# Reordering the issue of loads, splits, evictions and head steps in a three-stage attention and expert kernel

**Trace summary.** How to read it: one execution, slowest core, us unless ns; L and a number is a source line. 1 busy time by engine, 2 the same in 40 slices (tenths; PEclk the granted TensorE clock), 3 DMA queues, 4 the chain that set the end, 5 groups by cost and what they waited for, 6 DMA issues and landing times.

```text
span 440.7 us, 12179 instructions
## 1 busy us (share of the span) xinstructions
PE 420.1 (95%) x5284; PEld 337.6 (77%) x5284; DVE 239.5 (54%) x466; ACT 156.2 (35%) x228; POOL 199.2 (45%) x191
## 2 busy tenths in 40 slices
PE   4999999999999998999999999999999999999892
PEld 2877888888888787788877887878878888777682
DVE  2685744635546567714346347266054666668386
ACT  4543252433333322434113311323665556630000
POOL 3646047554530336276003343000998777735720
PEclk9999999999999999999999999999999999999997
DMA  7932005020000002040201301104577778644753
GB/s 263 400 158 91 6 1 194 4 97 3 3 3 1 3 4 97 4 155 16 84 0 72 120 1 49 49 1 150 185 262 239 264 263 269 209 145 125 203 184 103
DMA packets 15884, 49.36 MB, mean 112 GB/s; under 512 B 2480, under 2 KB 2896, under 8 KB 13136
## 3 DMA queue, kind: packets, MB, share of 16 engines
q1 hardware_dynamic: 12368, 38.02, 24.2%
q0 software_dynamic: 2880, 9.44, 6.8%
q10 hardware_dynamic: 576, 1.05, 0.7%
HBM read 39.06 MB, written 9.44 MB: 110 GB/s over the span
## 4 chain that ended last, share of the span: by engine, by line
PE 80%; DVE 6%; POOL 4%; issue 4%; DMA 4%; ACT 1%; SPq 0%; POOLq 0%; DVEq 0%
PE bank L415 21%; PE bank L417 20%; PE bank L416 20%; PE bank L506 4%; POOL w_lo L1148 3%; DMA b_exp<-b_experts_dram 3%; PE bank L532 3%; PE bank L461 2%; PE bank L588 2%; PE bank L566 2%; PE bank L515 1%; PE bank L604 1%; DVE x L1759 1%; PE bank L471 1%; PE bank L474 1%
## 5 line engine op out<-in xcount | busy, mean ns | idle before, releaser
L1148 POOL TENSOR_TENSOR w_lo<-w_stage,w_hi 128x512 fp32r<-128x512 f32 x48 | 62.2, 1329 | 17.7 <-ACT w_hi L872 17.7
L415 PE MATMUL bank<-xt_hi,w_hi 128*128 128x512 f32 x160 | 66.8, 417 | 0.5 <-issue 0.5
L417 PE MATMUL bank<-xt_hi,w_lo 128*128 128x512 f32 x160 | 62.7, 392 | 0.0
L416 PE MATMUL bank<-xt_lo,w_hi 128*128 128x512 f32 x160 | 62.4, 390 | 0.0
L1176 POOL TENSOR_TENSOR p_rows<-p_rows,row_inv 128x512 f32<-128x512 f32 x16 | 16.7, 1046 | 76.1 <-DVE row_inv L1428 76.1
L900 ACT ACTIVATE q_t<-bank,bias_col 128x512 f32<-128x512 f32 x24 | 16.5, 688 | 72.6 <-PE bank L417 72.6
L415 PE MATMUL bank<-w_hi,xt_hi 128*128 128x512 f32 x96 | 39.0, 406 | 1.3 <-DVE xt_lo L1331 1.3
L1275 POOL DMA_INDIRECT g_rows<-xn_rows_dram,row_token x20 | 20.7, 1033 | 40.7 <-DVE row_token L1709 31.8
L417 PE MATMUL bank<-w_hi,xt_lo 128*128 128x512 f32 x96 | 37.5, 391 | 0.0
L416 PE MATMUL bank<-w_lo,xt_hi 128*128 128x512 f32 x96 | 37.5, 390 | 0.0
L415 PEld LDWEIGHTS bank<-xt_hi,w_hi 128*128 128x128 f32 x160 | 30.1, 188 | 7.8 <-issue 2.3
(11 more groups left out here) (193 smaller groups left out, 902.5 us busy)
## 6 DMA issues: line engine op xcount, KB each, us to landing
w_stage<-weights_dram SPq DMA_DIRECT2D x9, 1024.0 KB, 4.9
y_rows_dram<-y_rows SPq DMA_DIRECT2D x20, 256.0 KB, 3.7
w_stage<-w_experts_dram SPq DMA_DIRECT2D x4, 1024.0 KB, 5.5
e_stage<-w_experts_dram SPq DMA_DIRECT2D x4, 1024.0 KB, 5.3
c_stage<-ctx_tail_dram SPq DMA_DIRECT2D x3, 1024.0 KB, 5.3
x<-x_in_dram SPq DMA_DIRECT2D x2, 1024.0 KB, 13.2
xn_rows_dram<-xn SPq DMA_DIRECT2D x8, 256.0 KB, 2.1
b_exp<-b_experts_dram SPq DMA_DIRECT2D x8, 256.0 KB, 5.8
```

Source lines behind the costliest of these rows:

```text
L415: pe.matmul(out, l_hi(c), r_hi(c), start=(c == 0), stop=False)
L416: pe.matmul(out, l_hi(c), r_lo(c), start=False, stop=False)
L417: mm = pe.matmul(out, l_lo(c), r_hi(c), start=False, stop=(c == KC - 1))
L1148: ins = pool.tensor_tensor(w_lo[:, k, c, :], stage[:, c, :], w_hi[:, k, c, :].bitcast(F32), ALU.subtract)
```

**Timings so far.**

- median of 3 runs: 442.79 us (441.54 to 443.29)
- the profiled execution: 442.46 us, its span 440.7 us
- busy TensorE matmul / weight load: 420.1 us (95%) / 337.6 us (77%)
- busy VectorE / ScalarE / GpSimd: 239.5 (54%) / 156.2 (35%) / 199.2 us (45%)
- mean granted TensorE clock: 0.994 of full speed
- chain that ended last: PE 80%, DVE 6%, POOL 4%, issue 4%, DMA 4%, ACT 1%

**Computes.**

```python
x = x + cross_attention(layernorm(x), ctx, ctx, mask, ...)   # 16 heads of 32, keys of a 257 long context
x = x + self_attention(layernorm(x), ...)                    # one head of 512
x = x + ffn(layernorm(x), ...)

def ffn(x, W_qkv, b_qkv, W_gate, b_gate, W_experts, b_experts):
    q, k, v = split(x @ W_qkv + b_qkv)                        # 16 heads of 32
    attn_out = softmax(q @ k.T / sqrt(32)) @ v
    top_g, top_i = top_k(softmax(x @ W_gate + b_gate), 2)
    combine = sum(one_hot(top_i, 8) * top_g[..., None], axis=2)
    expert_out = einsum("bsd,edf->bsef", x, W_experts) + b_experts
    return attn_out + einsum("bsef,bse->bsf", expert_out, combine)
```

**Modification.** No operation is added or taken away, but for one small split in two. Moved are:

- SyncE: the bias row of an expert is loaded when the tile before its predecessor rank's first is out, ahead of the weight; the weight of the rank four further is loaded two tiles later than before, and the value weight with it.
- GpSimd: two of the first four gathers stand behind the low split of the first expert's weight. In the first stage, the inverse deviation of tiles 4 to 7 is worked out in two pairs.
- VectorE: in the last steps of the cross attention the low part of a turned tile is taken out ahead of the step's softmax; in the last stage one softmax sum stands ahead of the first two gathered tiles.
- The head steps stand at tiles 0, 3, 6, 9, 12, 15, 18 and no longer at 2, 5, 8, 11, 14, 16, 18, and ScalarE and TensorE take head 0 (and ScalarE the keys of head 1) earlier.
- TensorE: the head outputs of tile 6 stand inside the value product of tile 7, behind its first chunk, and no longer behind it.

```diff
--- before.py
+++ after.py
@@ -50,7 +50,7 @@
 CAPACITY = 3 * P
 ROUTED_END = START[1:]
 DENSE_END = [NT * (r + 1) for r in range(E)]
-HEADS_AT = {2: 1, 5: 2, 8: 3, 11: 4, 14: 5, 16: 6, 18: 7}
+HEADS_AT = {0: 1, 3: 2, 6: 3, 9: 4, 12: 5, 15: 6, 18: 7}
 ADDED_AT = {3: (0, 1), 4: (2,), 5: (3, 4), 6: (5,), 7: (6, 7)}
 FAR = 2 * NR * P
 
@@ -391,11 +391,10 @@
                 for i in range(NR):
                     sp.wait_ge(sem["y_ev"], i + 1)
                     sp.dma_start(y_rows_d[i * P:(i + 1) * P, :], y_rows[:, i % 4, :]).then_inc(sem[f"y_out{i % 4}"], 16)
-                    r = RANK_OF[i]
-                    if i == START[r] and r + 4 <= E:
-                        load_w(W_AT["ex", 4] + r)
-                    if i == START[r] and 1 <= r < E - 1:
-                        load_expert_bias(r + 1, ROUTED_END)
+                    if i + 1 in START[1:E - 1]:
+                        load_expert_bias(START.index(i + 1) + 1, ROUTED_END)
+                    if i - 2 in START[:E - 3]:
+                        load_w(W_AT["ex", 4] + START.index(i - 2))
             with sp.Else():
                 for e in range(4, E + 1):
                     load_w(W_AT["ex", 0] + e)
@@ -615,9 +614,14 @@
                             pe.wait_ge(sem["v_ev"], t - 3)
                         out = bank[t % 4][:]
                         ts = slice(t * P, (t + 1) * P)
-                        three_passes(out, lambda c: xt_hi[:, c, ts], lambda c: xt_lo[:, c, ts],
-                                     lambda c: w_hi[:, k, c, :], lambda c: w_lo[:, k, c, :]).then_inc(sem["n_mm"], 1)
-                    if t >= 1:
+                        for c in range(KC):
+                            pe.matmul(out, xt_hi[:, c, ts], w_hi[:, k, c, :], start=(c == 0), stop=False)
+                            pe.matmul(out, xt_hi[:, c, ts], w_lo[:, k, c, :], start=False, stop=False)
+                            mm = pe.matmul(out, xt_lo[:, c, ts], w_hi[:, k, c, :], start=False, stop=(c == KC - 1))
+                            if c == 0 and t == NT - 1:
+                                head_outputs(t - 1)
+                        mm.then_inc(sem["n_mm"], 1)
+                    if 1 <= t < NT - 1 or t == NT:
                         head_outputs(t - 1)
 
             def later_stages():
@@ -705,14 +709,14 @@
                 features(("fk", 0, 3))
                 features(("fk", 1, 0))
                 features(("fk", 1, 1))
+                self_heads(0)
                 features(("fk", 1, 2))
-                self_heads(0)
                 routed_turn(0)
                 routed_turn(1)
                 features(("fk", 1, 3))
@@ -1064,12 +1068,13 @@
             out_t(("fk", 0, 2), 5, k_t)
             split_w(("ex", 0))
             out_t(("fk", 0, 3), 5, k_t)
-            out_t(("fk", 1, 0), 5, k_t)
 
             def block_keys(t):
 
                 out_of_bank(act, ("fk", t // 4, KC - 1))
-                if t >= 2:
+                if t == 1:
+                    act.wait_ge(sem["share_done"], 1)
+                elif t >= 2:
                     act.wait_ge(sem["f_mm"], t - 1)
                 for h in range(HG):
                     ins = act.activation(k_bd[t % 2][:, :, :, h * S:(h + 1) * S],
@@ -1091,12 +1096,14 @@
 
             act.wait_ge(sem["place_mm"], 1)
             block_keys(0)
+            out_t(("fk", 1, 0), 5, k_t)
             out_t(("fk", 1, 1), 5, k_t)
             split_w(("ex", 1))
+            head_exponentials(0)
             out_t(("fk", 1, 2), 5, k_t)
             gathered_hi(0)
             gathered_hi(1)
-            head_exponentials(0)
+            block_keys(1)
             out_t(("fk", 1, 3), 5, k_t)
             act.wait_ge(sem["crowded_set"], 1)
             crowded = act.value_load(crowded_i[0:1, 0:1], min_val=0, max_val=1)
@@ -1110,14 +1117,15 @@
                         split_w(WEIGHTS[W_AT["ex", 2] + START.index(i - 1)], ROUTED_END)
                     if i - 3 in HEADS_AT:
                         head_exponentials(HEADS_AT[i - 3])
-                    if i in HEADS_AT:
+                    if i in HEADS_AT and i >= 1:
                         block_keys(HEADS_AT[i])
                 head_exponentials(NT - 1)
             with act.Else():
                 for e in range(2, E + 1):
                     split_w(WEIGHTS[W_AT["ex", 0] + e], DENSE_END)
                 for t in range(1, NT):
-                    block_keys(t)
+                    if t >= 2:
+                        block_keys(t)
                     head_exponentials(t)
             act.end_ifs()
 
@@ -1189,7 +1197,8 @@
                     pool.tensor_tensor(c_lo[:, 0, c, :], c_stage[:, c, :], c_hi[:, 0, c, :].bitcast(F32), ALU.subtract).then_inc(sem["c0_lo_done"], 1)
                 value_weight_low()
                 inv_std(0, slice(0, 4))
-                inv_std(0, slice(4, NT))
+                inv_std(0, slice(4, 6))
+                inv_std(0, slice(6, NT))
                 split_w("xq")
                 split_c(1)
                 for n in range(4 * NQ):
@@ -1279,9 +1288,11 @@
             pool.wait_ge(sem["row_token_done"], 1)
             for j in range(4):
                 pool.wait_ge(sem[f"xn_out{j}"], 32)
-            for i in range(4):
-                gather(i)
+            gather(0)
+            gather(1)
             split_w(("ex", 0))
+            gather(2)
+            gather(3)
             split_w(("ex", 1))
             pool.wait_ge(sem["crowded_set"], 1)
             crowded = pool.value_load(crowded_i[0:1, 0:1], min_val=0, max_val=1)
@@ -1454,6 +1465,8 @@
                 for n in range(4 * NQ):
                     if n >= 2:
                         take_out(dve, n - 2, 1)
+                    if n >= 14:
+                        low(1, n - 14)
                     softmax_head(n)
                     if n == 11:
                         dve.wait_ge(sem["xb_done"], NT)
@@ -1463,8 +1476,6 @@
                         elif group[0] == "xo" and n < 4 * NQ - 1:
                             projected(group[1])
                             statistics(1, group[1])
-                    if n >= 14:
-                        low(1, n - 14)
                     if n >= 12:
                         scale(1, n - 12)
                     if n == 4 * NQ - 1:
@@ -1734,9 +1745,9 @@
                                   gt_hi[:, i % 2].bitcast(F32), ALU.subtract).then_inc(sem["gt_lo_done"], 1)
 
             heads_softmax_head(0)
+            heads_softmax_sum(0)
             gathered_low(0)
             gathered_low(1)
-            heads_softmax_sum(0)
 
             def expert_bias(e, out, i):
 
@@ -1798,7 +1809,6 @@
                         heads_softmax_head(HEADS_AT[i - 2])
                 routed_out(NR - 2)
                 routed_out(NR - 1)
-                heads_softmax_sum(NT - 2)
                 heads_softmax_head(NT - 1)
                 heads(NR, True)
             with dve.Else():
```

**Forecast.** TensorE, busy for 95% of the span, was taken to bound the kernel almost from end to end. Waits of 3.8 us removed, less 0.4, 0.3, 1.1 and 0.4, gave a 1.6 us gain: 441.2 us, between 439.2 and 443.3.

**Outcome.** The kernel now needs 2.5% more time.

| | before | after |
|---|---|---|
| median | 442.17 us (441.21 to 443.29, 4 runs) | 452.59 us (450.48 to 456.89, 4 runs) |
| profiled execution / span | 442.46 us / 440.7 us | 456.89 us / 455.0 us |
| mean granted TensorE clock | 0.994 | 0.980 |
| TensorE matmul busy | 420.1 us | 426.2 us |

The ratio of after to before is 1.0249 (1.0214 to 1.0283): slower by 2.5%. The profiled execution is the slowest of the four, so differences between its rows and those of before add up to 14.3 us where the medians differ by 10.4.

A forecast was written before the change was run, and what follows sets the result against it.

The forecast's parts named there:

- The waits taken away: TensorE's idle time in front of its matmuls: four waits forecast to go, together 3.8 us.
- tile 4's normalised rows: TensorE's wait for these rows, forecast to go as their deviation comes without tiles 6 and 7: 0.8 us.
- a turned tile's low part: TensorE's wait for this low part, forecast to go because it now fits before the softmax: 1.3 us.
- two for gathered rows behind a late bias row: Two waits for gathered rows' low part, 1.7 us together; the first laid to VectorE standing 4.18 us behind a bias row.
- The term of 0.4 us: Head 1's keys, four activations ahead of the eviction at 322.30, which had 1.60 us idle before it: 0.4 us added.
- The late weights: Value weight asked for later, which may hold up ScalarE for another 0.3 us.
- The tail: 128 small matmuls move into the last value product, take 1.2 us; VectorE's additions behind it end 1.1 us later.
- a stall that might fall there: The small matmuls' stall of 2.19 us can now fall inside the last value product: 0.4 us added.
- The strongest way to the other side: Stall ahead of last value product's end, value weight holding ScalarE 2 us, removed waits met again later: 445.3 us, slower.
- the whole stall of 2.19 us: Small matmuls' stall with nothing to wait for, falling wholly ahead of the last value product's end in the 445.3 us case.

**Why the prediction was wrong.**

It forecast 441.2 us, a gain of 1.6 us, between 439.2 and 443.3; the changed kernel takes 452.59 us, 10.4 us more than before and far outside. **The main cause is that weights are asked for two tiles later.** With the weight loads alone put back to their old tiles the kernel took 446.1 us, 6.5 us less. In the changed kernel's trace ScalarE stood 4.30 us for the last expert's weight and 6.52 us for the value weight, and TensorE waited 3.47 and 1.45 us for keys and low parts that ScalarE owed it behind those splits. Two smaller causes are head 0's softmax sum ahead of the gathered tiles (3.3 us) and head outputs inside the last value product (2.9 us). Each was put back alone too, but there the intervals just touch the changed kernel's; together they are worth 6.9 us, clear of noise, and the traces show each at work.

**The waits taken away: right, with some luck in the sum.** The prediction named 3.8 us of waits that would go: for tile 4's normalised rows, for a turned tile's low part, and two for gathered rows behind a late bias row. The first two are gone in the changed kernel (0.5 us of that came back as a longer issue gap early in the kernel, 1.0 for 0.5 us). VectorE's waits for bias rows, 6.8 us in all before, are gone as well. The two waits of TensorE behind them were replaced by new ones, and are gone once the three parts are put back: that kernel took 439.18 us, 3.5 us under before (1.9 to 4.7 us by its interval), against 3.8 less 0.4 = 3.4 us by the prediction's own terms. With the 0.5 us of the longer gap the traces' waits give 2.9 us, so the close match is partly luck. The term of 0.4 us, for head 1's keys ahead of the last key eviction, was right: in that kernel the first expert product starts right behind the eviction, as before, and TensorE's wait for it is 1.19 us where it was 0.82.

**The late weights: the step that failed most.** The prediction priced only the value weight, at 0.3 us; ScalarE stood 6.52 us for it. The last expert's weight was not priced at all, and ScalarE stood 4.30 us for it. Its load moved from 363.09 to 373.05 us, and ScalarE comes to its split at about 376.6 (the end of its instruction before): 3.6 us are left for a load that took until 380.9. The profile before had the numbers. The expert's load, asked for behind the row stored at 367.90 and no longer at 361.37, lands by the median of its like (5.3 us) at about 373.6, and ScalarE came to the split at 373.74: an estimate with no slack left, and some weights took up to 9.0 us. The value weight, asked for behind the row stored at 383.77, lands by an estimate at 388.7 or later with 4.6 us for the fastest of its like, and ScalarE was free for it at 381.2. About 4 us of that go off because the row itself comes earlier once its bias is in time; a wait of some 3 us is left, ten times the 0.3.

The second mistake was to treat the two weights as separate. The value weight is asked for behind a tile's output row, that row stands on VectorE behind a gathered tile's low part, and ScalarE makes the high part for it behind the late split. Of the second load's move from 372.94 to 388.01 some 4 us come from the first delay: with the weights put back the row behind which it is asked for was stored at 384.13, in the changed kernel at 387.64, though the latter had begun its first expert product 0.9 us earlier.

**The softmax sum ahead of the gathered tiles: not priced.** The prediction gave it no term. The new order put a VectorE multiply of two SBUF operands beside GpSimd's four subtractions, and the multiply took 4.37 us. With GpSimd held back until it was done it took 0.69 us and the kernel 448.2 us, 1.35% over before instead of 2.49%. The Trainium skill, page "SBUF — State Buffer", section "Who interferes with whom", says that a VectorE instruction with two SBUF inputs contends with a GpSimd instruction that reads SBUF, and that the loser blocks instead of slowing down. The trace agrees on the blocking: 4.37 us against 0.69, and the multiply ended only when all four subtractions were over, not the one beside which it began. The kernel before showed it already, in smaller: the same multiply took 1.29 us beside the same split, and nothing urgent stood behind it.

**The tail: the mechanism right, the size too small.** The prediction took 1.1 us for the head outputs inside the last value product and 0.4 us for a stall that might fall there. With that part put back the kernel took 449.65 us, so it cost 2.9 us by the medians. In the traces the last two values are 4.2 to 4.8 us apart with the head outputs behind the product and 6.8 to 10.2 us with them inside. The stall does fall inside each time (0.96 to 1.91 us), and in the two longest cases the matmuls behind it ran at the low clock.

**The clock: left out.** TensorE had run at full clock from beginning to tail before the change (granted 1.00 in every stretch up to 430 us), and the prediction had no term for its fall. In the changed kernel the granted clock was 0.66 and 0.69 in the stretches behind the two long waits, and 512-column matmuls started 0.43 us apart instead of 0.23. The Trainium skill, page "TensorE: Matmul & The Clock Gate", section "Wait — 56ns, not 53.3ns?", gives 426.7 ns from start to start at 1.2 GHz and 215.7 ns at 2.4 GHz for back-to-back matmuls of 512 columns; the trace agrees for the low level and has some 15 ns more at the high one. At the first expert product the fall cost 1.3 us beside a wait that had grown by 1.6 us. What it cost in all was not measured apart from the waits.

**The strongest way to the other side**, 445.3 us, named two of the right places: the whole stall of 2.19 us inside the last value product (1.63 us fell there), and 2 us of ScalarE's time for the value weight (6.52). It took them as separate costs and left out the last expert's weight, the softmax sum and the clock.

**What to carry to other kernels.**

A load that is asked for later has a deadline: the time at which an in-order engine comes to the instruction that uses it, not the time at which the data are needed. Compare the new issue time plus the longest landing time of such loads with that, for every load that moves, and look at what else stands behind that instruction. When an operation is moved ahead of an urgent one, its price is not its duration alone but its duration beside whatever runs then; a row of the same operation that is longer than its fellows says so. And where TensorE is busy for 95% of the time, a wait of 2 to 3 us can be followed by a loss in clock: 1.3 us were lost to the lower clock behind one of 2.46 us, none behind one of 2.80.

**What the runs showed of the hardware.**

- VectorE's multiply of 128x512 with both operands in SBUF took 0.69 us alone, 1.17 to 1.59 us where it met one or the last of GpSimd's subtractions of 1.26 us, and 4.34 to 4.37 us in three kernels. In these three it started 1.21 to 1.23 us behind the start of the first of four subtractions, just before that one ended, and finished some 0.55 us behind the end of the fourth. Where it started 0.34 us behind the start of the first (at 339.07 in the changed kernel), it was done 0.56 us behind the end of that one, and GpSimd's four took 5.47 us instead of 5.03. Whether it is the moment of the start that decides was not tried.
- The clock fell behind waits of TensorE of 2.46, 3.47 and 2.86 us, and behind one of 2.1 us (granted 0.65 over the 4 us in which it ended), but not behind one of 2.80 us in the kernel with the softmax sum put back, which then waited 2.27 us more ten microseconds later at a clock of 1.00. The length of a wait alone does not tell. That kernel's other three executions had a lower mean granted clock (0.981 to 0.989) than this one (0.994), so one trace does not stand for all.
- The small 32x32 matmuls of the head outputs stall once or more in every run, 128 to 256 of them in a row, with no semaphore behind it in the profile (2.19 us before, 0.96 to 1.91 us inside the product). Moving them moved the stall with them. What it is was not tried.
